# Mask rows copied on chip instead of by DMA, v projected per batch, ten search rounds ahead of the loop

## The edit

The mask rows are built once, 128 columns wide, on partitions 64 to 127 of three tiles, and summed by VectorE; ScalarE copies them into slot 0 of `q_aug` and `k_aug`, VectorE into slot 1. The eight mask DMAs and the two for the constant rows are gone. The matmuls that used 123 rows use 128. v is projected two tiles at a time in the loop (step 10, for the next batch), with its bias folded into the bias row of the output; the logits have small matmuls of their own. The prelude has ten search rounds, the loop ten pairs. The first expert starts at step 19, and each next one 8 steps later.

```diff
-    KC = KM + FINE + 2 * GROUPS
+    BLOCK, GROUP_ROW, ORDER_ROW, FINE_ROW = 64, 80, 88, 96
+    KC = P
...
-        LEAD_BITS = LEAD - HALF_STEPS
-        BIT_STEPS = (2,) * 12 + (1,)
+        LEAD_BITS = LEAD - 1
+        BIT_STEPS = (2,) * 10
...
-        MARK, RANK, PLACE, SPREAD, SLOT_META = 13, 15, 16, 17, 18
-        FIRST_EXPERT = 21
-        SPACING = 7
+        MARK, RANK, PLACE, SPREAD, SLOT_META = 10, 12, 13, 14, 15
+        FIRST_EXPERT = 19
+        SPACING = 8
-        FIND, SCALE, TURN, GATE_UP, GATED, DOWN, SCATTER = -2, 5, 6, (7, 9), (8, 10), 11, 12
+        FIND, SCALE, TURN, GATE_UP, GATED, DOWN, SCATTER = -4, 5, 6, (7, 9), (8, 10), 11, 12
...
+            if s == 10:
+                return [("v", n + 1)] if n + 1 < B else []
...
-            sp.dma_start(k_aug[KS:KM].rearrange("p b h t -> p (b h) t"),
-                         neg_ones[:].unsqueeze(1).broadcast_to([PARTS, 2 * HEADS, S])).then_inc(k_set, 16)
...
-            for i in range(3):
-                set_mask(i)
             for n in range(2):
                 for i in range(PARTS):
                     store_qk(n, i)
...
+            act.wait_ge(mask_sum, 3)
+            for t, aug in ((0, q_aug), (1, k_aug)):
+                act.activation(aug[:].rearrange("p b h t -> p b (h t)").bitcast(F32)[BLOCK:P, 0].rearrange(
+                    "p (r t) -> p r t", t=P // 2), mask_rows[:].rearrange("p t c -> p (t c)").bitcast(F32)[
+                    BLOCK:P, t * P // 2:(t + 1) * P // 2].unsqueeze(1).broadcast_to([P - BLOCK, 2 * HEADS, P // 2]),
+                    ACT.Copy).then_inc(mask_up[0], 1)
...
+            def sum_mask():
+
+                dve.wait_ge(mask_cut, 7)
+                dve.tensor_tensor(mask_rows[:], fine_rows[:], group_rows[:], ALU.add).then_inc(mask_sum, 1)
...
+            def set_mask_second_slot():
+
+                dve.wait_ge(mask_sum, 3)
+                for t, aug in ((0, q_aug), (1, k_aug)):
+                    dve.tensor_copy(aug[BLOCK:P, 1].rearrange("p h (u t) -> p (h u) t", u=2),
+                                    mask_rows[BLOCK:P, t].unsqueeze(1).broadcast_to([P - BLOCK, 2 * HEADS, P])
+                                    ).then_inc(mask_up[1], 1)
...
-            take_vg(0)
+            rest(1)
+            set_mask_second_slot()
+            shift_logits()
             make_bits()
-            take_vg(1)
-            rest(1)
-            take_vg(2)
-            take_vg(3)
-            shift_logits()
-            max_unit(0, 0)
...
-            for v in range(HALF_STEPS, LEAD):
-                search_step(v - HALF_STEPS)
+            for v in range(LEAD):
+                if v > 0:
+                    search_step(v - 1)
                 max_unit(0, v)
+                if v == HALF_STEPS - 1:
+                    split_m(0, 0)
...
+            def project_v(n, ps):
+
+                for u in range(2):
+                    ins = pe.matmul(ps[:, u * P:(u + 1) * P], xnT[:, (2 * n + u) * P:(2 * n + u + 1) * P], wv_sb[:],
+                                    start=True, stop=True)
+                return ins
```

More of the change, by code:

```diff
@@ L40, in attention_moe_block @@
     assert E == P and S == 2 * P and NE == B and HEADS == 16 and CAP == CHUNK and TILES * NE == P
+    assert BLOCK <= KS and KM <= GROUP_ROW and FINE_ROW + FINE == P
     x_tok = x.rearrange("b (u p) e -> p (b u) e", p=P)
@@ L71, in attention_moe_block @@
         zero16 = sb("zero16", [PARTS, S], BF16)
-        fine_rows = sb("fine_rows", [FINE, 2, S], BF16)
-        group_rows = sb("group_rows", [GROUPS, 2, S], BF16)
-        order_rows = sb("order_rows", [GROUPS, 2, S], BF16)
+        fine_rows = sb("fine_rows", [P, 2, P], BF16)
+        group_rows = sb("group_rows", [P, 2, P], BF16)
+        order_rows = sb("order_rows", [P, 2, P], BF16)
+        minus_row = sb("minus_row", [P, 1])
+        mask_rows = sb("mask_rows", [P, 2, P], BF16)
         ones = sb("ones", [P, P])
@@ L92, in attention_moe_block @@
         neg_half = sb("neg_half", [P, CT])
-        neg_ones = sb("neg_ones", [PARTS, S], BF16)
         xn = sb("xn", [P, TILES, ROW])
@@ L98, in attention_moe_block @@
         bq_scaled = sb("bq_scaled", [P, 1])
-        wvg_sb = sb("wvg_sb", [P, ROW])
-        bv_sb = sb("bv_sb", [P, E])
+        wg_sb = sb("wg_sb", [P, NE])
+        wv_sb = sb("wv_sb", [P, E])
+        bv_col = sb("bv_col", [P, 1])
+        bv_wide = sb("bv_wide", [P, P])
+        bias_row = sb("bias_row", [P, E])
         bp_sb = sb("bp_sb", [P, E])
@@ L181, in attention_moe_block @@
         const_sb = sem("const_sb")
-        neg_ones_up = sem("neg_ones_up")
-        k_set = sem("k_set")
         mask_set = sem("mask_set")
-        mask_rows_up = sem("mask_rows_up")
-        mask_in = sem("mask_in")
+        mask_cut = sem("mask_cut")
+        mask_sum = sem("mask_sum")
+        mask_up = [sem("mask_up0"), sem("mask_up1")]
         v_set = sem("v_set")
@@ L195, in attention_moe_block @@
         qk_ps = sem("qk_ps")
-        vg_ps = sem("vg_ps")
+        logits_ps = sem("logits_ps")
+        v_ps = sem("v_ps")
+        bv_up = sem("bv_up")
+        bias_ps = sem("bias_ps")
+        bias_up = sem("bias_up")
         bq_up = sem("bq_up")
@@ L203, in attention_moe_block @@
         part2_up = sem("part2_up")
-        vg_up = sem("vg_up")
         parts_out = [sem("parts_out0"), sem("parts_out1")]
@@ L348, in load_qk @@
                     rows = slice(i * PARTS * D, (i + 1) * PARTS * D)
+                    if n < 2 and half == 0 and i == PARTS - 1:
+                        sp.wait_ge(mask_up[n], 2)
                     q = qk_dram[n, 0, i].rearrange("(a d h) t -> a d (h t)", a=2, d=D)[half]
@@ L357, in load_qk @@
                                  zero16[:].unsqueeze(1).broadcast_to([PARTS, 8, S])).then_inc(qk_in[n % 2][half], 16)
[L359 to L366, removed]
             for c in range(CHUNKS):
@@ L371, in _ @@
             sp.dma_start(bqk_sb[:], b_qk).then_inc(w_in, 16)
-            sp.dma_start(wvg_sb[:, 0:E], w_v).then_inc(w_in, 16)
-            sp.dma_start(wvg_sb[:, E:ROW], w_gate).then_inc(w_in, 16)
-            sp.dma_start(bv_sb[:], b_v.partition_broadcast(P)).then_inc(w_in, 16)
+            sp.dma_start(wg_sb[:], w_gate).then_inc(w_in, 16)
+            sp.dma_start(wv_sb[:], w_v).then_inc(wp_in, 16)
+            sp.dma_start(wp_sb[:], w_p).then_inc(wp_in, 16)
+            sp.dma_start(bv_col[:], b_v.rearrange("(e o) -> e o", o=1)).then_inc(wp_in, 16)
             sp.dma_start(bp_sb[:], b_p.partition_broadcast(P)).then_inc(wp_in, 16)
-            sp.dma_start(wp_sb[:], w_p).then_inc(wp_in, 16)
-            sp.wait_ge(neg_ones_up, 1)
-            sp.dma_start(k_aug[KS:KM].rearrange("p b h t -> p (b h) t"),
-                         neg_ones[:].unsqueeze(1).broadcast_to([PARTS, 2 * HEADS, S])).then_inc(k_set, 16)
             sp.wait_ge(consts_up, 3)
-            sp.dma_start(q_aug[KS:KM].rearrange("p b h t -> p (b h) t"),
-                         zero16[:].unsqueeze(1).broadcast_to([PARTS, 2 * HEADS, S])).then_inc(k_set, 16)
-            for i in range(3):
-                set_mask(i)
             for n in range(2):
@@ L437, in _ @@
         def _(pool):
-            pool.memset(neg_ones[:], -1.0).then_inc(neg_ones_up, 1)
             pool.memset(ones[:], 1.0).then_inc(consts_up, 1)
@@ L458, in find_rstd @@
                                    neg_half[:], ALU.pow).then_inc(rstd_up, 1)
[L460 to L464, removed]
@@ L471, in _ @@
-            pool.affine_select(out=order[:, 1], in_=order[:, 1], compare_op=ALU.is_equal, fill=0.0, base=0,
-                               pattern=[[0, 2], [1, GROUPS], [0, 16]], channel_multiplier=-1).then_inc(mask_rows_up, 1)
+            pool.wait_ge(mask_set, 8)
+            fine_all = fine_rows[:].rearrange("p t (j r) -> p t j r", r=4)
+            pool.affine_select(out=fine_all, in_=fine_all, compare_op=ALU.is_equal, fill=0.0, base=FINE_ROW,
+                               pattern=[[0, 2], [1, FINE], [0, 4]], channel_multiplier=-1).then_inc(mask_cut, 1)
@@ new lines, in _ @@
+            pool.wait_ge(mask_set, 19)
+            group_all = group_rows[:].rearrange("p t (g i) -> p t g i", g=GROUPS)
+            pool.affine_select(out=group_all, in_=group_all, compare_op=ALU.is_equal, fill=0.0, base=GROUP_ROW,
+                               pattern=[[0, 2], [1, GROUPS], [0, 16]], channel_multiplier=-1).then_inc(mask_cut, 1)
+            order = order_rows[:].rearrange("p t (g i) -> p t g i", g=GROUPS)
+            pool.affine_select(out=order[:, 0], in_=order[:, 0], compare_op=ALU.is_gt, fill=0.0, base=-ORDER_ROW,
+                               pattern=[[-1, GROUPS], [0, 16]], channel_multiplier=1).then_inc(mask_cut, 1)
@@ new lines, in _ @@
+            pool.affine_select(out=order[:, 1], in_=order[:, 1], compare_op=ALU.is_equal, fill=0.0, base=ORDER_ROW,
+                               pattern=[[1, GROUPS], [0, 16]], channel_multiplier=-1).then_inc(mask_cut, 1)
```

(161 more changed lines are left out.)

11 lines of the change are left out of this document (removed).

## The program it belongs to

```python
xn = layernorm(x)                                   # x: 8 x 256 x 128, float32
h = xn @ W1 + b1                                    # q, k, v per head
w = einsum('bhqd,bhkd->bhqk', q, k) / sqrt(8)
a = einsum('bhqk,bhkd->bhqd', softmax(w * mask - (1 - mask) * 1e6), v)   # causal mask
attn = a @ Wp + bp
scores = softmax(xn @ wg, axis=-1)                  # 2048 tokens x 8 experts
top_scores, sel = top_k(scores.T, 512)              # each expert takes its 512 best tokens
routed = xn[sel] * top_scores
y = (silu(routed @ w1) * (routed @ w3)) @ w2        # per expert
out = x + attn + zeros.at[sel].add(y)
```

## Where the time went without the edit

| what | before |
|---|---|
| time, median of 3 | 259.58 us (258.82 to 264.82) |
| the profiled execution's time, and its span | 259.46 us, 257.7 us |
| PE, DVE, ACT, POOL busy | 190.2, 173.1, 112.3, 109.3 us |
| exponentials of the loop (96, one per step) | first at 50.7 us, last at 247.6 us |
| row maxima (L836, 128x512) | 684 ns each, 96 of them |
| expert down projection (L1220, 128x128 float32 matmul) | 280 ns each |
| granted TensorE clock | 0.50 of full from 20 to 90 us, mostly 1.00 from 130 us |
| PE busy, by 10 us from 130 to 240 | 8.3 to 10.0 us of 10 |
| the chain that ended last | POOL 20% (scatters 10%, gathers 9%), issue 17%, PE 10% |

### Its profile

One profiled execution on the slowest core, in us unless ns is written; L12 is line 12 of the kernel. 1 busy time (PEld: TensorE's weight loads), 2 busy tenths in 40 slices (PEclk: granted clock), 3 DMA queues, 4 the chain that ended last, 5 costly groups with the idle time before them and its releaser, 6 DMA issues.

```text
span 257.7 us, 4990 instructions
## 1 busy us (share of the span) xinstructions
PE 190.2 (74%) x1801; PEld 134.3 (52%) x1801; DVE 173.1 (67%) x536; ACT 112.3 (44%) x222; POOL 109.3 (42%) x101
## 2 busy tenths in 40 slices
PE   0567225465766876596999969899897989999771
PEld 0456113353534654374586745658574765757440
DVE  6693228968587689987578664777686868775213
ACT  5142000024326267365365535455645464656750
POOL 7625400001011014151418877386868768653600
PEclk9995555555555599589899989999999999999997
DMA  6585343416056534413235563363646464330455
GB/s 194 118 115 59 86 138 116 144 51 184 19 152 182 164 109 128 140 34 110 61 104 114 131 150 59 79 143 94 138 93 143 95 137 92 80 34 7 42 163 163
DMA packets 35362, 28.10 MB, mean 109 GB/s; under 512 B 3370, under 2 KB 32522, under 8 KB 35338
## 3 DMA queue, kind: packets, MB, share of 16 engines
q1 hardware_dynamic: 29274, 23.26, 32.5%
q0 software_dynamic: 5632, 4.33, 12.1%
q10 hardware_dynamic: 432, 0.20, 0.3%
HBM read 17.31 MB, written 8.45 MB: 100 GB/s over the span
## 4 chain that ended last, share of the span: by engine, by line
POOL 20%; issue 17%; PE 10%; DVE 7%; DMA 5%; ACT 2%; DVEq 0%; POOLq 0%; ACTq 0%
POOL expert_sum L522 10%; POOL xg L510 9%; DMA xg<-token_table,tok_index 4%; PE pv_ps L1167 2%; PE gate_ps L1220 1%; PE gate_ps L1211 1%; DMA q_aug<-mT 1%; ACT oT L654 1%; DVE xg_scaled L948 1%; POOL rank_e L532 1%; DVE before L933 1%; DVE result L1012 1%; DVE row_m L836 1%; PE pv_ps L1171 1%; PE up_ps L1213 1%
## 5 line engine op out<-in xcount | busy, mean ns | idle before, releaser
L836 DVE TENSOR_REDUCE row_m<-nat_ps 128x2 f32<-128x512 f32 (+1 forms) x96 | 64.2, 684 | 26.6 <-PE nat_ps L1130 13.6
L646 ACT ACTIVATE probs<-tr_ps 128x512 f32<-128x512 f32 x96 | 56.3, 594 | 45.4 <-PE tr_ps L1148 22.7
L522 POOL DMA_INDIRECT expert_sum<-y_sb,tok_index x32 | 51.2, 1601 | 33.6 <-ACT y_sb L638 25.9
L483 POOL TENSOR_TENSOR qk_parts_sb<-qk_rest,qk_parts_sb 128x512 bf16<-128x512 f32 x7 | 8.1, 1154 | 75.6 <-ACT qk_parts_sb L569 75.6
L510 POOL DMA_INDIRECT xg<-token_table,tok_index x32 | 32.0, 999 | 19.0 <-DVE tok_index L939 10.4
L1128 PE MATMUL nat_ps<-k_aug,q_aug 72*128 72x128 bf16 x128 | 24.5, 242 | 0.6 <-DVE row_m L836 0.6
L1130 PE MATMUL nat_ps<-k_aug,q_aug 123*128 123x128 bf16 x128 | 24.8, 245 | 0.0
L1146 PE MATMUL tr_ps<-q_aug,k_aug 123*128 123x128 bf16 x128 | 23.1, 234 | 1.2 <-DMA q_aug<-mT 0.8
L1148 PE MATMUL tr_ps<-q_aug,k_aug 75*128 75x128 bf16 x128 | 23.2, 234 | 0.0
L1167 PE MATMUL pv_ps<-probs,v_aug 128*32 128x256 f32 x256 | 22.7, 429 | 0.6 <-ACT oT L654 0.3
L1123 PE MATMUL nat_ps<-k_aug,q_aug 123*128 123x128 bf16 x128 | 14.3, 243 | 10.1 <-DMA k_aug<-qk_parts 9.1
(11 more groups left out here) (167 smaller groups left out, 384.9 us busy)
## 6 DMA issues: line engine op xcount, KB each, us to landing
q_aug<-qk_parts SPq DMA_DIRECT2D x48, 96.0 KB
k_aug<-qk_parts SPq DMA_DIRECT2D x48, 96.0 KB
qk_parts<-qk_parts_sb SPq DMA_DIRECT2D x24, 128.0 KB, 2.1
w_sb<-w SPq DMA_DIRECT2D x24, 128.0 KB
token_table<-xn SPq DMA_DIRECT2D x4, 272.0 KB, 3.0
x_nat<-x SPq DMA_DIRECT2D x4, 256.0 KB, 3.7
expert_sum<-x_bias SPq DMA_DIRECT2D x4, 256.0 KB, 3.2
q_aug<-fine_rows SPq DMA_DIRECT2D x1, 512.0 KB
```

The source lines that it names most:

```text
L522: pool.indirect_dma_start(out=acc[:, :], out_offset=bass.IndirectOffsetOnAxis(ap=tok_index[:, e, s:s + 1], axis=0), in_=y_sb[:, e % 2, s, ...
L646: act.activation(probs[:, s % 6, :], tr_ps[s % 2][:], ACT.Exp).then_inc(exp_up, 1)
L836: dve.tensor_reduce(dst, nat_ps[v % 2][:].rearrange("p (h k) -> p h k", h=heads), AX_X, ALU.max).then_inc(nat_max, 1)
```

## A guess before measuring

It took the q and k store, queued behind mask copies, then search and expert work as the path: prelude to 41.5, search 77, gather 96, loop 238.5, plus 12: 250, or 248 if TensorE absorbs part. Predicted 248.5 us, 242 to 255.

## Timing with the edit

Run time went up by 1.2%.

The changed kernel took 263.42 us, median of four runs (262.78 to 264.12); the kernel before, in the runs beside it, 261.11 us (258.82 to 264.82). The ratio is 1.0115 with a 95% interval of 1.0059 to 1.0171: slower by about 1%, where 248.5 us, about 5% faster, had been forecast. The profiled execution took 263.11 us, its span is 261.3 us. The table sets the moments that the prediction named beside those of the two traces (the steps' times are the starts of ScalarE's exponentials, one per step).

A forecast was written before the change was run, and what follows sets the result against it.

The forecast's parts named there:

- the tail: From the loop's end to the end of the execution: the tail and 1.8 us between span and time add 12 us.
- the prelude: Ahead of the loop: first score matmul near 27 us, 9.5 us earlier; length kept, so it ends near 41.5 us.
- the stretch from the end of the search to the first gather: In the loop's early steps: nine steps at 2.1 us each, putting the first gather at 96 us instead of 111.4.
- The named way to the other side: In the prelude: VectorE's two mask copies, 684 ns per 512, delay gate and search some 8 us, ending at 256; no own chance.
- The end of the search itself: In the loop: 20 rounds instead of 25, at 3.57 us per pair, end at 77 us in step 10, not 94.7.
- The part after the first gather: To the last exponential: the same 136 us, plus two light steps at 1.4 us and v projections; loop ends near 238.5.
- the v projections: In the loop after the first gather: about 4 us added, at 280 ns a matmul; TensorE might absorb part, giving 248.
- the forecast's own sum: Over the whole kernel: loop end near 238.5 us plus 12 us behind it, given as 250 us.
- the other two stretches: Loop start to search end, 41.5 to 77 us, and first gather to last exponential, 96 to 238.5 us.

## Afterwards

### Why the prediction was wrong

**The main cause of the measured outcome, a loss in place of a gain, is the spacing of the experts.** With experts every 8 steps from step 19 the last of the eight begins at step 75 of 96 and its scatter-adds are issued at steps 87 to 90; with every 7 from step 21 it began at step 70. The last scatter was issued at 247.21 us, before at 241.46, and the sums are read back behind it in 4.97 us, for 3.54 of which VectorE stands and waits: from the last exponential to the end of the execution 15.6 us in place of 11.9, while the exponential itself stood at 247.5 against 247.6. With every 7 put back into the changed kernel (and the token search two steps ahead of the gather, as before) the time fell from 263.42 to 259.47 us, and with every 8 as the one change in the kernel before it rose from 261.07 to 269.88 us. The prediction took the tail as a constant of 12 us behind the loop's end and never followed the last expert to its scatter. That is the step that turned a small gain into a loss. Of the 12.6 us between the trace and the forecast's sum most lies in two other steps, the prelude (5.2 us) and the stretch from the end of the search to the first gather (6.7 us).

**The prelude gained 4 us, not 9.** The forecast was that q and k, stored and loaded sooner, bring the first score matmul to 27 us and the first loop step to 41.5; they came at 31.1 and 46.7. The first half of that argument held: without the mask DMAs the store and the loads of q and k went 8 and 11 us sooner. But the prediction looked only at q and k. The first score matmul now stands behind the gate, and there VectorE's product for the scores, two inputs in SBUF, took 4.21 us instead of 0.29 while GpSimd added the bias row to x (25.83 to 30.32 us). In the kernel before the same addition ended at 28.4 us, ahead of the product at 38.20. Without the addition the product took 0.29 us again. Two traces in which the product begins at the same moment, 28.61 us, one without the addition and one with it, have the first loop step at 45.13 and 49.05 us: 3.92 us, all of the difference. On top of every 7, leaving out the addition was worth 2.8 us in time, 256.67 against 259.47; in the changed kernel alone the runs did not resolve it (262.93 against 263.42). The Trainium skill, page "GPSIMD Engine Reference", section "1. Specifications", says that GpSimd shares its SBUF interfaces with VectorE and contends with instructions that have two SBUF inputs; the trace agrees, 4.21 us against 0.29.

**The named way to the other side did not happen.** It was two slow mask copies on VectorE, 5.5 us each at the rate of the row maxima. They took 1.22 and 2.18 us and ended at 22.2 us; VectorE then waited 1.77 us for the logits, so they delayed nothing there. The Trainium skill, page "VectorE: DVE Perf Modes", section "Side-by-side: where the cycles go for N=2048 bf16", gives single-source bf16 work in its fastest mode four elements a cycle. An estimate by that page for 4,096 elements is 1.23 us, and the first copy's 1.22 agrees.

**The search ended 14 us sooner, and little came of it.** The forecast priced the nine steps from the end of the search to the first gather at 2.1 us each, the mean of steps 13 to 21 before: 19 us, and the gather at 96. They took 25.7 us, and the gather came at 106.5. The end of the search itself was nearly right (80.8 us, forecast 77). But it now ends in step 10 and not in step 13, so three more attention steps lie behind it, and those steps were not cheap. Steps 10 to 20 took 25.9 us in the changed kernel and 26.1 before, although five rounds of search had gone from them. The windows of the changed kernel show who held them (us, busy us of PE, PEld, DVE, ACT, POOL with instructions, granted clock, DMA share, GB/s):

```profile
80.28:86.04 5.76, 5.76 (x50) 4.33 (x50) 2.06 (x9) 2.36 (x6) 0.00 (x0) 0.64 0.59 163
...
87.95:98.39 10.44, 4.94 (x44) 3.65 (x48) 9.49 (x27) 4.45 (x11) 3.85 (x3) 0.66 0.37 111
```

In the first, step 10 to 11, TensorE is busy all the time, much of it at its lower level (0.50 until 84 us) and with the new v projection in the same step as the projection of q and k; VectorE is busy for 2.06 us of 5.76. In the second, steps 13 to 16, VectorE works off the choice of tokens, 9.49 us of 10.44. So, read from these windows, one limit only made way for the next. The v projection has a small part in it: without it steps 10 to 20 took 24.4 us. No run took out the choice of tokens, so its part is not shown. The rounds themselves are on the path: with ten of the thirty left out, steps 0 to 10 took 22.0 us in place of 33.6 and the time fell to 249.44 us. Moving five of them into a prelude that must wait for them spared nothing in these traces. And the gather did not follow the tokens: its indices were there at 99.9 us, but it stands at step 19 of GpSimd's program and was issued at 106.47.

**The part after the first gather was about right.** Forecast were 142.5 us from there to the last exponential, measured 141.0, against 136.2 before. Of the 4 us by which steps 20 to 95 were longer than before (141.3 against 137.3), 1.4 went away with the v projections, for which the forecast had put 4: with them left out the stretch took 140.0 us, and the time, 263.12 us, did not fall. Their share may be larger, since in that execution the granted clock stood at 0.50 for 10.2 us of the stretch, in the changed kernel for 6.8. With every 7 the stretch took 141.0 us in the changed kernel, so the spacing doesn't explain the rest there. With every 8 the lead over the kernel before, still 5.0 us at step 82, went in steps 82 to 87, where the last expert's matmuls now lie. What makes up the remaining 2 to 3 us is open.

In sum, by the two traces: 4.0 us won ahead of step 0 and kept to step 20, 4 us lost in steps 20 to 95, 3.7 us lost behind the loop. Against the forecast's own sum (238.5 and the tail of 12, 250.5 us) the profiled execution's 263.1 us are 12.6 more: 5.2 up to step 0, 6.7 from the end of the search to the first gather and 3.6 in the tail, less 2.9 in the other two stretches, which came out shorter than forecast.

### What to carry to other kernels

When a schedule is stretched, follow its last item to the end of the program: what counts is where the last expert's results land against the last step of the loop, and the read that must wait for them. A round of a serial search that is moved ahead is no gain where the loop's start waits for it; here only rounds that were dropped were a gain. Before an operation is moved in time, look at what the neighbouring engine does at its new place: the same 0.29 us product cost 4.2 us beside GpSimd's long addition.

### What the runs showed of the hardware that was not expected

VectorE's product with two SBUF inputs did not end until GpSimd's addition had: it began at 26.26 us and ended at 30.47, the addition ended at 30.32. The reciprocal just ahead of it, with one input, took 0.25 us beside the same addition, as it did in the run without the addition. A copy slowed too: the second mask copy took 2.18 us beside GpSimd's work in the changed kernel, and 1.22 us with GpSimd idle in the run without loop projections.

TensorE's rate in the prelude differed between executions of the same instructions. The sixteen small logit matmuls that start at 15.69 us took 2.16 us in the changed kernel and 3.58 us in the run without v projections in the loop, whose prelude has the same program, and there step 0 came 2.4 us later. The granted clock doesn't tell the two apart: it reads 1.00 for a stretch of the second one's loop that does about the same work in the same time as at 0.50 in the changed kernel. In that trace no lower value is recorded before 94.8 us. Timelines of these matmuls and windows of the first loop steps, first the changed kernel, then the other:

```profile
15.69 2.16 PE L1073 MATMUL gate_ps<-wg_sb,xnT 128*128 128x8 f32 x16
...
50.00:61.00 11.00, 6.97 (x51) 4.70 (x51) 7.81 (x35) 3.92 (x8) 1.15 (x1) 0.50 0.39 114
```

```profile
15.69 3.58 PE L1073 MATMUL gate_ps<-wg_sb,xnT 128*128 128x8 f32 x16
...
52.00:63.00 11.00, 6.80 (x48) 4.81 (x52) 8.18 (x36) 4.25 (x9) 1.15 (x1) 1.00 0.39 112
```
